# Helical attention: heads taken four apart, results left over used features and moved in long transfers, staging in two parts, weights loaded beside the attention before it

### Which function is being tuned?

```python
q = x @ Wq.T + bq; k = x @ Wk.T + bk; v = x @ Wv.T + bv
q_hel = einsum('bshd,hed->bshe', qh, Whel) + bhel        # 64 helical features of each head
k_hel = einsum('bshd,hed->bshe', kh, Whel) + bhel
qn = _scramble(_l2norm(q_hel.reshape(b, s, h, p, 2)).transpose(0, 2, 3, 1, 4))
kn = _scramble(_l2norm(k_hel.reshape(b, s, h, p, 2)).transpose(0, 2, 3, 1, 4))
helical = einsum('bhpsc,bhptc->bhst', qn, kn) / p
dot = einsum('bshd,bthd->bhst', qh, kh) / sqrt(hd)
attn = softmax(0.5 * dot + 0.5 * helical)
out = einsum('bhst,bthd->bshd', attn, vh).reshape(b, s, e) @ Wo.T + bo
```

### What does the change do?

The four heads of a turn are four apart (k, k+4, k+8, k+12) instead of neighbours, and a loop body holds four turns. The plain query features of a head go to the rows 8k to 8k+7 of its 32 rows; the keys of all heads come in one transfer of 128 rows. The result of a turn is written by ScalarE over features in `la_stack` or `la_qk` that have been used, and moved to `XN` and `XNT` for four sequences at a time: 48 transfers for each group of four sequences instead of 128. Those of the last group are issued in the stage `lo`, half by SyncE and half by ScalarE. Staging has two buffers, each refilled every fourth turn. TensorE's body has `score` ahead of `attend`, and VectorE writes the scaled features with their halves apart. The weights of helical attention are loaded by SyncE at the end of its list for `latent_attention`, and GpSimd prepares the two zeroed tiles there.

```diff
@@ -607,7 +607,7 @@
...
-def latent_attention(nc, sh, w_down, w_up, w_q, w_out):
+def latent_attention(nc, sh, hw, w_down, w_up, w_q, w_out):
...
@@ -648,6 +649,7 @@
...
+                hw.load(sp, hel_zeroed, hel_loaded)
...
@@ -672,6 +674,7 @@
...
                 nc.gpsimd.tensor_scalar(wqs[:], wqs[:], SCALE, None, ALU.mult).then_inc(wq_scaled, 1)
+                hw.clear(nc, pool, hel_zeroed, hel_picked)
                 pool.wait_ge(lat_ok, CHUNKS)
...
@@ -1542,7 +1545,56 @@
...
+class HelicalWeights:
+    LOADS = 8 + 4 * HEADS
...
+    def clear(self, nc, pool, zeroed, picked):
+        nc.gpsimd.memset(self.hel[:], 0.0).then_inc(zeroed, 1)
+        nc.gpsimd.memset(self.pick[:], 0.0).then_inc(zeroed, 1)
+        pool.wait_ge(zeroed, 2)
+        for z in range(2):
+            for c1 in range(2):
+                for j in range(2):
+                    view = self.pick[:, z, c1, 64 * j:64 * j + 64].rearrange("p (u c d) -> p u c d", c=2, d=8)[:, :, c1, :]
+                    nc.gpsimd.affine_select(out=view, in_=view, compare_op=ALU.not_equal, fill=1.0,
+                                            base=-16 * z - 8 * j, pattern=[[-32, 4], [-1, 8]],
+                                            channel_multiplier=1).then_inc(picked, 1)
+    def load(self, sp, zeroed, loaded):
+        for i, m in enumerate((self.Wq, self.Wk, self.Wv, self.Wo)):
+            sp.dma_start(self.raw[:, i, :], m).then_inc(loaded, 16)
+        sp.dma_start(self.bqs[:], self.bq.rearrange("(p a) -> p a", a=1)).then_inc(loaded, 16)
+        sp.dma_start(self.bks[:], self.bk.rearrange("(p a) -> p a", a=1)).then_inc(loaded, 16)
+        sp.dma_start(self.bvb[:], self.bv.partition_broadcast(P)).then_inc(loaded, 16)
+        sp.dma_start(self.bob[:], self.bo.partition_broadcast(P)).then_inc(loaded, 16)
+        sp.wait_ge(zeroed, 1)
+        for head in range(HEADS):
+            u, k = head // 4, head % 4
+            for c1 in range(2):
+                row, col = 64 * (u % 2) + 32 * c1, 64 * (k % 2) + 16 * u + 8 * c1
+                sp.dma_start(self.hel[row:row + 32, k // 2, :, col:col + 8],
+                             self.Whel[head].rearrange("(p c) d -> p c d", c=2)).then_inc(loaded, 16)
+                sp.dma_start(self.bias[row:row + 32, 2 * k + u // 2, :],
+                             self.bhel[head].rearrange("(p c) -> p c", c=2)).then_inc(loaded, 16)
+        sp.wait_ge(loaded, 16 * self.LOADS)
+def helical_attention(nc, sh, hw):
...
@@ -1687,89 +1697,93 @@
...
+            KINDS = 4
+            GROUP = 4
...
-            feat = ps.sb("feat", [P, 2, 2, SEQ])
+            unit = ps.sb("unit", [P, 2, 2, 2, 2, HALF])
+            feat = ps.sb("feat", [P, KINDS, 2, SEQ])
...
-            outT = ps.sb("outT", [P, 2, SEQ])
-            staged = ps.sb("staged", [P, 2, P])
-            staged_ok = ps.sem("staged_ok")
+            staged = ps.sb("staged", [P, 2, 2, HALF])
...
+            def out_cols(k, b, n):
+                if k < 2:
+                    return stack[:, :, bass.ds(BATCH * k + b, n), :]
+                return qk[:, k - 2, bass.ds(b * SEQ, n * SEQ)]
+            def move_out(eng, g, i, sem):
+                k, u, side = i % KINDS, i // KINDS % UNITS, i // (KINDS * UNITS)
+                head = UNITS * u + k
+                rows = slice(32 * u + HD * side, 32 * u + HD * side + HD)
+                to = (heads, totals)[side][head * HD:(head + 1) * HD, bass.ds(g * GROUP * SEQ, GROUP * SEQ)]
+                if k < 2:
+                    for a in range(2):
+                        eng.dma_start(to.rearrange("p (b a s) -> p b a s", b=GROUP, a=2)[:, :, a, :],
+                                      stack[rows, a, bass.ds(BATCH * k + g * GROUP, GROUP), :]).then_inc(sem, 16)
+                else:
+                    eng.dma_start(to, qk[rows, k - 2, bass.ds(g * GROUP * SEQ, GROUP * SEQ)]).then_inc(sem, 16)
+            MOVES = KINDS * UNITS * 2
+            GROUPS = BATCH // GROUP
+            LANDED = 16 * 3 * MOVES // 2
             with nc.Block() as block:
                 @block.sync
                 def _(sp):
-                    def features(half, b, r):
-                        m = 2 * BATCH * half + 2 * b + r
-                        reached(sp, score_mm, UNITS * (m - 1))
+                    def features(m, b, k):
+                        reached(sp, score_mm, UNITS * (m - 3))
                         for u in range(UNITS):
-                            head = 8 * half + 4 * r + u
-                            sp.dma_start(feat[32 * u:32 * u + HD, r, :, :], qk[head * HD:(head + 1) * HD, :, bass.ds(b * SEQ, SEQ)]
-                                         ).then_inc(feat_ok[r], 16)
-                    def outputs(half, b, r):
-                        o = 2 * BATCH * half + 2 * b + r
-                        sp.wait_ge(out_ok, o + 1)
-                        for u in range(UNITS):
-                            head = 8 * half + 4 * r + u
-                            for buf, row in ((heads, 32 * u), (totals, 32 * u + HD)):
-                                sp.dma_start(buf[head * HD:(head + 1) * HD, bass.ds(b * SEQ, SEQ)],
-                                             outT[row:row + HD, r, :]).then_inc(moved[r], 16)
-                    def stage(n):
-                        reached(sp, hel_mm, 2 * n)
-                        sp.dma_start(staged[:], stack[:, :, bass.ds(n, 1), :].rearrange("p a z s -> p a (z s)")
-                                     ).then_inc(staged_ok, 16)
-                    def step(half, b, last=False):
-                        for r in range(2):
-                            if not isinstance(b, int) or b >= 2:
-                                outputs(half, b - 2, r)
-                            elif half > 0:
-                                outputs(half - 1, b + BATCH - 2, r)
-                            features(half, b, r)
-                            if r == 0 and not last:
-                                stage(half * BATCH + b + 1)
+                            head = UNITS * u + k
+                            sp.dma_start(feat[32 * u + HD * k:32 * u + HD * k + HD, k, 0, :],
+                                         qk[head * HD:(head + 1) * HD, 0, bass.ds(b * SEQ, SEQ)]).then_inc(feat_ok[k], 16)
+                        sp.dma_start(feat[:, k, 1, :], qk[:, 1, bass.ds(b * SEQ, SEQ)]).then_inc(feat_ok[k], 16)
+                    def stage(m, b, z):
+                        reached(sp, hel_mm, m - 2)
+                        sp.dma_start(staged[:, z, :, :], stack[:, :, bass.ds(BATCH * z + b, 1), :]
+                                     .rearrange("p a z s -> p a (z s)")).then_inc(staged_ok[z], 16)
+                    def turn(g, i):
+                        b, k = g * GROUP + i // KINDS, i % KINDS
+                        m = 4 * b + k
+                        if k % 2 == 0:
+                            stage(m, b, k // 2)
+                        features(m, b, k)
+                        if i >= 8 and (not isinstance(g, int) or g > 0):
+                            sp.wait_ge(out_ok, 16 * g)
+                            for n in range(4 * (i - 8), 4 * (i - 8) + 4):
+                                move_out(sp, g - 1, n, moved)
                     sp.wait_ge(bare, 1)
-                    stage(0)
-                    for half in range(2):
-                        step(half, 0)
-                        step(half, 1)
-                        with sp.Fori(2, BATCH - 1) as b:
-                            step(half, b)
-                        step(half, BATCH - 1, half == 1)
-                    for b in range(BATCH - 2, BATCH):
-                        for r in range(2):
-                            outputs(1, b, r)
-                    for r in range(2):
-                        sp.wait_ge(moved[r], 16 * 2 * UNITS * (TURNS // 2))
+                    for i in range(16):
+                        turn(0, i)
+                    with sp.Fori(1, GROUPS) as g:
+                        for i in range(16):
+                            turn(g, i)
+                    sp.wait_ge(moved, LANDED * (GROUPS - 1))
...
@@ -1780,55 +1794,49 @@
...
-                    for half in range(2):
-                        reached(pool, hel_mm, 2 * BATCH * half)
-                        nc.gpsimd.tensor_copy(wh[:], helT[:, half]).then_inc(wh_ok, 1)
-                        if half == 0:
-                            skewed_part(pool, 0, 2 * BATCH, body)
-                    skewed_part(pool, 2 * BATCH, TURNS, body)
...
+                    skewed(pool, TURNS, LAG, body, KINDS)
...
                 @block.tensor
                 def _(pe):
...
-                    def score(m, j):
+                    def score(m, k):
+                        j = k % 2
...
-                                    nc.tensor.matmul(ps_score[:, 2 * i + h, c * SEQ:(c + 1) * SEQ], unit[rows, j, i, c, 0:P],
-                                                     unit[rows, j, i, :, P:SEQ], start=c == 0, stop=False)
```

(153 more changed lines are left out.)

34 lines of the change are left out of this document (12 added, 22 removed).

### What does the profiler show before the change?

The page is one execution under the profiler, slowest core; times in us unless marked ns, Lnnn a source line. Parts: engine busy times, 40 slices in busy tenths (PEclk is TensorE's granted clock), DMA queues, the critical chain, the costliest instruction groups (busy, mean ns, idle before and its releaser), DMA issues. The chain is left out here.

```text
span 4303.4 us, 87712 instructions
## 1 busy us (share of the span) xinstructions
PE 3207.1 (75%) x22928; PEld 2524.5 (59%) x22928; DVE 2627.0 (61%) x8135; ACT 1840.7 (43%) x5245; POOL 1635.4 (38%) x2885
## 2 busy tenths in 40 slices
PE   6999999999973849999964756777776685333176
PEld 5888888888862737777753624555554473222155
DVE  5666666666651466666651535666664456999954
ACT  4555556555541325555531324555554333111123
POOL 2222222222216624444427604333432250666533
PEclk9999999999985979999975877888888797666578
DMA  8100000000011310000003200000000120000003
GB/s 138 27 0 4 4 4 1 4 4 0 4 31 57 92 27 2 5 2 4 3 31 89 78 5 17 18 16 18 18 18 14 42 61 20 1 1 1 1 18 90
DMA packets 154383, 104.45 MB, mean 24 GB/s; under 512 B 26160, under 2 KB 144192, under 8 KB 153984
## 3 DMA queue, kind: packets, MB, share of 16 engines
q1 hardware_dynamic: 141056, 75.70, 8.2%
q0 software_dynamic: 13184, 27.19, 1.8%
HBM read 45.86 MB, written 43.87 MB: 21 GB/s over the span
## 5 line engine op out<-in xcount | busy, mean ns | idle before, releaser
L351 POOL TENSOR_TENSOR aa_prob<-aa_prob,aa_inv 128x128 f32<-128x128 f32 (+1 forms) x512 | 249.2, 508 | 919.2 <-DVE aa_inv L567 919.2
L661 POOL TENSOR_TENSOR ab_prob<-ab_prob,ab_inv 128x128 f32<-128x128 f32 (+1 forms) x512 | 248.8, 507 | 334.2 <-DVE ab_inv L816 327.6
L374 PE MATMUL aa_proj<-aa_xs,aa_w 128*128 128x256 f32 x1280 | 362.3, 398 | 13.6 <-DMA aa_w<-in_L_attn_a_W_qkv 12.2
L784 ACT ACTIVATE ab_prob<-ab_ps_score,ab_low 128x128 f32<-128x128 f32 (+1 forms) x512 | 211.7, 424 | 303.6 <-PE ab_ps_turn L718 301.6
L482 ACT ACTIVATE aa_qkv<-aa_proj 128x512 f32<-128x512 f32 x384 | 229.4, 597 | 259.1 <-PE aa_proj L374 198.4
L1778 POOL TENSOR_TENSOR lm_sq<-lm_comp 128x512 f32<-128x512 f32 x128 | 161.2, 1259 | 398.7 <-DVE lm_comp L1945 392.4
L2238 PE MATMUL dr_bank<-da_rT,da_spread 128*128 (+1 forms) x256 | 96.3, 464 | 249.9 <-ACT dr_RW L2256 242.3
L2288 POOL TENSOR_TENSOR dr_toward<-dr_S,XN 128x64 f32<-128x64 f32 x512 | 180.6, 371 | 223.7 <-DVE dr_S L2317 160.8
L1934 DVE TENSOR_REDUCE lm_low<-lm_ps_score 128x2 f32<-128x512 f32 x256 | 164.2, 683 | 152.8 <-PE lm_ps_score L1830 152.8
L374 PEld LDWEIGHTS aa_proj<-aa_xs,aa_w 128*128 128x128 f32 x1280 | 213.8, 191 | 46.0 <-issue 13.8
L540 DVE SCALAR_TENSOR_TENSOR aa_look<-aa_th_look,aa_ahead 128x384 f32<-128x384 f32 x256 | 183.4, 716 | 89.2 <-ACT aa_th_look L488 89.2
(11 more groups left out here) (510 smaller groups left out, 9719.8 us busy)
## 6 DMA issues: line engine op xcount, KB each, us to landing
rt_pairs<-rt_empty SPq DMA_DIRECT2D x2, 4615.0 KB, 44.3
rt_slots<-rt_empty SPq DMA_DIRECT2D x2, 2515.5 KB, 45.0
fa_xin<-rt_back SPq DMA_DIRECT2D x8, 512.0 KB, 7.2
fb_xin<-rt_back SPq DMA_DIRECT2D x8, 512.0 KB, 7.2
lm_staged<-la_stack SPq DMA_DIRECT2D x32, 128.0 KB, 2.2
lm_feat<-la_qk SPq DMA_DIRECT2D x256, 16.0 KB
XN<-lm_outT SPq DMA_DIRECT2D x256, 8.0 KB
XNT<-lm_outT SPq DMA_DIRECT2D x256, 8.0 KB
```

The lines of the kernel that those rows point to most:

```text
L351: ins = nc.gpsimd.tensor_tensor(prob[:, h, a:b], prob[:, h, a:b], inv[:, h, t:t + 1].broadcast_to([P, b - a]), ALU.mult)
L374: ins = nc.tensor.matmul(proj[:, i * SEQ:(i + 1) * SEQ], w[:, m, :], xs[:, k, :], start=True, stop=True)
L661: ins = nc.gpsimd.tensor_tensor(prob[:, h, a:b], prob[:, h, a:b], inv[:, h, t:t + 1].broadcast_to([P, b - a]), ALU.mult)
L784: nc.scalar.activation(prob[:, h, a:b], ps_score[:, h, a:b], ACT.Exp, bias=low[:, h, t:t + 1], accum_out=total[:, h, t:t + 1]).then_inc(ex ...
```

### How fast was the old version?

| | |
|---|---|
| time, median of 3 | 4308.48 us (4297.06 to 4308.74) |
| the profiled execution: its own time, its span | 4305.09 us, 4303.4 us |
| busy over the span: PE, DVE, ACT, POOL | 75%, 61%, 43%, 38% |
| first and last issue of plain features in `lm` | 2588.3 us, 3300.4 us |
| granted TensorE clock, mean of the span | 0.864 |

### What was expected?

TensorE was taken to set the pace, its turn falling from 11.3 to 10.0 us. Sum: 4308 - 83 (loop) - 8 (early weights) + 9 (last group's issues) = 4226 us, between 4185 and 4275.

### Faster or slower?

The edit saved 3.3% of the run time.

The changed kernel takes 4163.34 us (median of 4 runs, 4154.18 to 4168.66), where the kernel before took 4307.65 us beside it: a ratio of 0.9674, 95% interval 0.9649 to 0.9699. It is 144 us faster; 4226 us, between 4185 and 4275, had been forecast.

The account below looks back on a forecast made before the run.

Parts of the forecast that it names:

- TensorE idles 2.3 us per turn behind ScalarE's last copy, and the scores can fill that.: Before TensorE's product with the values: next turn's score products fill the 2.3 us idle, though not all comes back.
- 83 us in the loop: Attention loop: saving forecast from putting the scores ahead of the value product, 1.3 us x 64 turns.
- The 1.0 us of wait that was kept: TensorE's turn: wait expected to remain, as the second half of the scores still waits for the last two heads' exponentials.
- TensorE works 9.0 us per turn, so the turn will be 10.0 us.: TensorE's loop: 9.0 us of work per turn plus about 1.0 us of wait gives 10.0 us, down from 11.3.
- SyncE's queue has room, so fewer and longer moves pay nothing in the loop.: SyncE's transfer list: 192 issues replace 512, but the queue had room, so no gain in the loop.
- The early weights save the 7.5 us wait.: Before the first transposes: moving the weights removes the 7.5 us wait, entered as 8 us in the sum.
- The last moves issued by ScalarE cost 9 us.: Last group: 24 issues before ScalarE's first logarithm take 17 us where it waited 8.3, losing about 9 us.
- the chain of exponentials, copies and value product is as long as before, so the turn stays at 11.3 us and the time is 4315 us.: Rival on the attention loop: turn stays 11.3 us, only the slower tail is left, 4315 us; same 0.06, slower 0.06.

### Why was the prediction right in its direction and wrong in its size?

The main cause: the kernel had two limits at nearly the same level, TensorE's order and SyncE's list of transfers, and the change removed both. With TensorE's scores moved ahead of the product with the values, and nothing else changed, the kernel took 4293 us beside 4299 (ratio 0.9984); with everything but that move it took 4290 us beside 4299 (ratio 0.9975); with both it took 4163 us beside 4308 (ratio 0.9674). The gain is nearly all interaction. In 500 us in the middle of the attention stage a turn (four heads of one sequence) went from 11.16 to 9.01 us.

- *TensorE idles 2.3 us per turn behind ScalarE's last copy, and the scores can fill that.* Right for the changed kernel: that wait is gone, and TensorE's idle time per turn went from 2.64 to 1.33 us, by 1.31 us, which is what the sum had for the whole turn. But the forecast gave all of its 83 us in the loop to this reordering, and by itself it saved 5 us. The 1.0 us of wait that was kept lies elsewhere than forecast, too: some 0.2 us per turn ahead of the scores, and 1.15 us ahead of the helical product, for ScalarE's copy of the result.
- *TensorE works 9.0 us per turn, so the turn will be 10.0 us.* This term was mis-sized, and it is why the number was off. The 9.0 us are durations added up; the same sum in the changed kernel is 8.1 us (518.9 us over 64 turns), and with it and the 1.0 us of wait the turn would have been forecast at 9.1 us. The 9.0 us held a low clock that the gap itself brought. Three stretches of the kernel before show it: right after a gap, later in the same turn, and after the next gap (stretch, length, busy time and instructions of PE, PEld, DVE, ACT, POOL, then the granted clock, DMA share, GB/s):

```profile
2870.40:2873.80 3.40, 3.40 (x26) 1.92 (x28) 1.59 (x3) 0.00 (x0) 3.05 (x4) 0.56 0.08 14
2874.70:2877.90 3.20, 3.20 (x35) 2.29 (x33) 1.93 (x4) 2.28 (x6) 0.00 (x0) 1.00 0.05 9
2881.30:2885.30 4.00, 4.00 (x48) 2.61 (x48) 1.67 (x3) 0.42 (x1) 3.04 (x4) 1.00 0.07 13
```

  After some gaps the clock stood near half, 1.2 of 2.4 GHz, and the product with the values took 1.94 us instead of 1.07, as the timeline of the kernel before has it:

```profile
2870.36 1.94 PE L1813 MATMUL lm_ps_hel<-lm_probT,lm_vq 128*32 128x256 f32 x16 [2.30 <-ACT lm_probT L1904]
2872.22 2.56 PE L1824 MATMUL lm_ps_score<-lm_unit 64*128 64x256 f32 x16
...
2881.30 1.07 PE L1813 MATMUL lm_ps_hel<-lm_probT,lm_vq 128*32 128x256 f32 x16 [2.34 <-ACT lm_probT L1904]
2882.30 2.00 PE L1824 MATMUL lm_ps_score<-lm_unit 64*128 64x256 f32 x16
```

  After the second of these gaps, as long as the first, the clock stood at 1.00, so a gap does not lower it each time. Without the gap TensorE's busy time per turn fell from 8.52 to 7.68 us, by 0.84 us, 54 us over 64 turns, most of the 63 us that the forecast was off. Three useless matmuls in the gap of the kernel before brought the product with the values from 503 down to 391 ns and the score products from 527 to 389, so it is the idle time and not the new layout; in the changed kernel with the old order they were at 530 and 518 ns. The Trainium skill, "TensorE: Matmul & The Clock Gate", Part 1, says that the array's clock is gated by how busy it has lately been, with an effective 1.2 or 2.4 GHz; by that rule a filled gap pays twice, and the traces here agree (0.86 before, 0.97 after).
- *SyncE's queue has room, so fewer and longer moves pay nothing in the loop.* Wrong, and the faulty step of the mechanism. With the old list, TensorE's new order only moved the wait: 98.9 us in 500 us for the staged features, whose refill was held behind eight moves and four feature transfers. Beside the new order, halving the moves (the softmax totals were left where they were) gave 4186 us; putting the refill ahead of the moves, with as many issues as before, gave 4243 us, a turn of 10.4 us. That is what the issues of one turn take, by the timeline of the kernel before:

```profile
2875.68 0.71 SPq L1733 DMA_DIRECT2D XN<-lm_outT  x1
...
2882.13 3.34 SPq L1723 DMA_DIRECT2D lm_feat<-la_qk  x4
2885.69 0.68 SPq L1739 DMA_DIRECT2D lm_staged<-la_stack  x1
2886.65 0.72 SPq L1733 DMA_DIRECT2D XN<-lm_outT  x1
```

  Eight moves and four features take 10.0 us from start to start, and the refill, in every second turn, 1.0 more: some 10.5 us on average in this stretch. Five more issues per turn in the changed kernel cost 69 us. At 11.2 us per turn this list hardly showed as a wait in the kernel before (13.9 us in 500 us, for staged features). It was read there as room, when it was a floor, some 0.7 us below the old pace and 1.5 us above the new one. The changed kernel issues 8.5 transfers per turn where the kernel before issues 12.5. So fewer issues are what let the new order pay; most of the gain came with half of the moves gone and one staging buffer. The step did not change the forecast time, as the change removes the issues in any case. The Trainium skill, "DMA: Bandwidth & Descriptors", section "Issuing engines are not separate DMA queues", says that issuing from several engines saves only the sequencer's time to start a transfer, usually a small matter. Here that time set the pace: the 16 DMA engines were 8% busy in the window before.
- *The early weights save the 7.5 us wait.* Right in kind and too large: the wait went from 7.5 to 1.4 us, and the first transposes came 5.3 us earlier.
- *The last moves issued by ScalarE cost 9 us.* Right in its size, with some luck: the 24 issues took 19.5 us and not 17, so that the first logarithm came 12.0 us later, and 2.3 us of that came back behind it. The tail from the last copy to the next layer's loads grew by 9.7 us.
- *On the other side: the chain of exponentials, copies and value product is as long as before, so the turn stays at 11.3 us and the time is 4315 us.* With the terms of the forecast, 8 us off and 9 us on, this is 4309 us and not 4315. The turn did stay at 11.2 us with the new order alone, but for SyncE's list and not for that chain: TensorE waited for staged features.

Together: 2.15 us x 64 = 138 us from the turns, 5 from the weights, 10 given back, 133 of the 144 us. About 4 us more lie in the layers behind (946 us from the next layer's first load to the end, 951 before); the rest, in the first and last turns of the stage and in the scatter between runs, was not traced. How much each of double staging, larger loop bodies and head grouping brings by itself was not tried. The kernel with the new order and half the moves has none of them and lies 23 us above the changed one, but it leaves the other half of the moves out, and it has neither the early weights nor the slower tail.

### What carries over to other kernels?

Before a wait is priced, take the busy time of every other engine's loop, the queue that issues transfers included, as a floor of the new pace: a list of 10.5 us looks harmless in a turn of 11.2 us and stops a turn of 9.0 us. An edit that gains nothing alone may be one half of a pair, so look at which wait took the place of the old one before it is dropped. And where TensorE's groups are longer just behind a gap than elsewhere, the gap's price is its length plus that excess.

### What did the runs show of the hardware?

- With a TensorE gap of 2.3 us in a turn of 11.2 us the granted clock was 0.86 on average over 500 us of the attention stage; with 1.3 us of idle time per turn it was 0.97. The same 16 products took 1.94 or 1.07 us. The sum of the idle time does not fix the clock: with the new order and half of the moves it was 0.92 at 1.4 us of idle time per turn, and with the new order and the refill first 0.91 at 2.1 us.
- A transfer of 8 rows cost SyncE 0.65 to 0.75 us to issue, and one of 128 rows (128 KB) 0.54 us for the keys and 0.68 to 0.72 for the staged features: the number of transfers mattered here and not their bytes. ScalarE needed about the same for each (medians of 0.72 and 0.77 us), 24 of them in 19.5 us.
